# Products of zeros on TensorE in seven places where it waits

**Trace summary.** One profiled execution on the slowest core, in us unless ns is written; L12 is line 12 of the kernel. 1 busy time (PEld: TensorE's weight loads), 2 busy tenths in 40 slices (PEclk: granted clock), 3 DMA queues, 4 the chain that ended last, 5 costly groups with the idle time before them and its releaser, 6 DMA issues. The chain is left out here.

```text
span 1892.1 us, 30184 instructions
## 1 busy us (share of the span) xinstructions
PE 1802.4 (95%) x10570; PEld 1242.4 (66%) x10580; DVE 1070.0 (57%) x1854; ACT 910.9 (48%) x1938; POOL 694.6 (37%) x627
## 2 busy tenths in 40 slices
PE   6999999999999899999999999899998999999998
PEld 3333688888887555788888887423334677887776
DVE  6776444444445665444444445788864676556544
ACT  3677533333333566433333333468874456445431
POOL 5200466666665110466666664600001345211200
PEclk9799999999999999999999999999999999999999
DMA  4400344444440320354444440490001000000000
GB/s 127 123 1 1 86 121 117 113 112 112 112 102 16 87 81 2 98 125 101 117 116 113 116 123 1 108 181 4 1 1 23 1 1 2 1 1 1 1 12 12
DMA packets 137931, 121.77 MB, mean 64 GB/s; under 512 B 84545, under 2 KB 122905, under 8 KB 137593
## 3 DMA queue, kind: packets, MB, share of 16 engines
q1 hardware_dynamic: 137817, 120.24, 25.5%
HBM read 111.41 MB, written 8.65 MB: 63 GB/s over the span
## 5 line engine op out<-in xcount | busy, mean ns | idle before, releaser
L1418 DVE TENSOR_TENSOR e_inner_lo<-e_inner,e_inner_hi 128x512 fp32r<-128x512 f32 x192 | 244.1, 1271 | 379.2 <-ACT e_inner_hi L1381 379.0
L1404 POOL TENSOR_TENSOR e_wsilu<-e_silu,e_rw 128x512 f32<-128x512 f32 x192 | 262.0, 1364 | 204.3 <-ACT e_silu L1375 186.4
L1351 PE MATMUL psum<-e_x_hi,e_w_hi 128*128 128x512 f32 x768 | 302.5, 394 | 4.7 <-DVE e_inner L1426 4.7
L1351 PE MATMUL psum<-e_x_hi,e_w_lo 128*128 128x512 f32 x768 | 299.2, 390 | 0.0
L1351 PE MATMUL psum<-e_x_lo,e_w_hi 128*128 128x512 f32 x768 | 298.9, 389 | 0.0
L1375 ACT ACTIVATE e_silu<-psum 128x512 f32<-128x512 f32 x192 | 114.7, 597 | 342.6 <-PE psum L1351 342.6
L1413 POOL TENSOR_TENSOR e_w_lo<-e_raw,e_w_hi 128x384 fp32r<-128x384 f32 x180 | 221.1, 1229 | 133.5 <-ACT e_w_hi L1392 121.9
L1351 PEld LDWEIGHTS psum<-e_x_hi,e_w_hi 128*128 128x128 f32 x768 | 144.1, 188 | 44.6 <-DVE e_inner L1426 15.6
L1088 DVE TENSOR_REDUCE c_mx<-psum 128x1 f32<-128x1024 f32 x128 | 150.6, 1219 | 27.4 <-PE psum L957 26.9
L1351 PEld LDWEIGHTS psum<-e_x_hi,e_w_lo 128*128 128x128 f32 x768 | 144.2, 188 | 30.5
L1351 PEld LDWEIGHTS psum<-e_x_lo,e_w_hi 128*128 128x128 f32 x768 | 144.2, 188 | 29.1
(11 more groups left out here) (354 smaller groups left out, 3171.6 us busy)
## 6 DMA issues: line engine op xcount, KB each, us to landing
e_rw<-e_rw_dram SPq DMA_DIRECT2D x56, 384.0 KB, 5.1
e_rw<-e_rw_dram SPq DMA_DIRECT2D x56, 256.0 KB, 5.4
e_raw<-in_L_ffn_w_gate SPq DMA_DIRECT2D x64, 192.0 KB, 2.6
e_raw<-in_L_ffn_w_up SPq DMA_DIRECT2D x64, 192.0 KB, 2.6
e_raw<-in_L_ffn_w_down SPq DMA_DIRECT2D x32, 384.0 KB, 3.6
e_rw<-e_rw_dram SPq DMA_DIRECT2D x72, 128.0 KB, 4.7
e_rw<-e_rw_dram SPq DMA_DIRECT2D x16, 192.0 KB, 3.0
c_parts_dram<-c_part SPq DMA_DIRECT2D x8, 384.0 KB, 2.5
```

The source lines that it names most:

```text
L1351: last = nc.tensor.matmul(bank[u % 2][:], self.w[a][s][:, KC * which + k, j * P:(j + 1) * P], self.x[b][:, k, h * HALF:(h + 1) * HALF], st ...
L1404: self.core.nc.gpsimd.tensor_tensor(self.wsilu[:, u % 2, :], self.silu[:, u % 2, :], self.rw[s][:, j, h * HALF:(h + 1) * HALF], ALU.mult). ...
L1418: self.core.nc.vector.tensor_tensor(self.inner_parts[1][:, u % 3, :], self.inner[:, u % 2, :], self.inner_parts[0][:, u % 3, :], ALU.subtr ...
```

**Timings so far.**

| what | value |
|---|---|
| median of 3 runs | 1894.64 us |
| profiled execution, its time | 1893.86 us |
| its span in the trace | 1892.1 us, 30,184 instructions |
| busy: TensorE / VectorE / ScalarE / GpSimd | 95% / 57% / 48% / 37% |
| mean granted clock of TensorE | 0.986 |
| clock in 10 us windows from 30 us | 0.83, 0.68, 0.50, 0.96, 1.00, 0.66 |
| clock in 200-210 us | 0.83 |
| clock in 10 us windows from 640 us | 0.89, 0.94 |
| clock in 10 us windows from 1210 us | 0.72, 0.94, 0.75, 0.91 |
| clock in 1450-1460 and 1460-1470 us | 0.84, 0.99 |
| clock in all other windows | 1.00 |

**Reference program.**

```python
x = x + attn_a0(layernorm(x))   # 16 heads, 4 of keys, blocks of 128   (first attention)
x = x + experts(layernorm(x))   # 64 experts, 8 of them per row
x = x + attn_b0(layernorm(x))   # sliding window and sinks             (second attention)
x = x + experts(layernorm(x))   # the same weights
x = x + attn_a1(x)              # its own norm, 16 heads, rope, full   (third attention)
x = x + ffn(x_normed)           # router over 8 experts, shared part
x = x + latent_attn(x_normed)   # low-rank queries, keys and values
x = x + ffn(x_normed)
```

**Change tried.** It adds products of zeros at seven places of TensorE's stream: between the turns and the made stacks of the first attention (4, 4, 1 and 2), ahead of each of the 16 maxima of its first phase (2 each), ahead of its first rows (10), at the end of the first block (10), ahead of the turn of the rows that enters each pass over the experts (5), ahead of the last six maxima of the third attention's first phase (2 each), and behind the third attention, before the norm's turn (8). The first and the fourth place also wait for copies that empty the bank they write.

```diff
@@ First.tensor
-        for n in range(3):
-            self.a.turn(pe, n)
+        def zeros(count):
+
+            for _ in range(count):
+                core.nc.tensor.matmul(core.bank[3][:], core.zero_h[:, 0:P], core.zero_h[:], start=True, stop=True)
+
+        self.a.turn(pe, 0)
+        self.a.turn(pe, 1)
+        pe.wait_ge(core.ones_made, 2)
+        pe.wait_ge(self.a.copied, TT)
+        pe.wait_ge(self.a.v_copied, TT)
+        zeros(4)
+        self.a.turn(pe, 2)
+        zeros(4)
         for n in range(5):
             self.made.make(pe, self.a, n)
+            zeros({2: 1, 4: 2}.get(n, 0))
         pe.wait_ge(start.const_made, 1)
 
         def ahead(what, p, *more):
+            if (what, p, *more) == ("rows", 0, 0):
+                zeros(10)
             if what == "max" and p == 0:
                 n = QUART * more[0] + more[1]
+                zeros(2)
                 if n in (2, 3):
                     self.a.turn(pe, n + 1)
...
             self.made.make(pe, c, n)
+        pe.wait_ge(c.copied, TT)
+        zeros(10)
@@ First.layer_of_tensor
         out.turn(pe, r, 1, (4, 5), attend.ctxs)
         pe.wait_ge(self.start.const_made, Start.CONSTS)
+
+        for _ in range(5):
+            core.nc.tensor.matmul(core.bank[2][:], core.zero_h[:, 0:P], core.zero_h[:], start=True, stop=True)
         moe.turn_rows(pe, r, 0, 3)
@@ Second.tensor
+        def zeros(count):
+
+            for _ in range(count):
+                core.nc.tensor.matmul(core.bank[7][:], core.zero_h[:, 0:P], core.zero_h[:], start=True, stop=True)
+
         def ahead(what, p, *more):
+            if what == "max" and p == 0 and QUART * more[0] + more[1] >= 2 + TT:
+                zeros(2)
             if what == "max" and p == 0 and 2 <= QUART * more[0] + more[1] < 2 + TT:
...
         attend.tensor(pe, c.wait_stacked, hook, ahead)
+        zeros(8)
         norm.turn(pe, 1, 0, (0, 1))
```

More of the change, by code:

```diff
@@ L2429, in tensor @@
             self.made.make(pe, c, n)
+        pe.wait_ge(c.copied, TT)
+        zeros(10)
     def layer_of_tensor(self, pe, r, proj, ahead):
-        norm, out, moe, attend, early = self.norm, self.out, self.moe, self.attends[r], self.early[r]
+        core, norm, out, moe, attend, early = self.core, self.norm, self.out, self.moe, self.attends[r], self.early[r]
         E = self.EARLY
```

**Outcome.** Run time stayed within half a per cent, down by 0.31%.

The changed kernel took 1888.87 us (median of 9 runs, 1880.52 to 1890.13); the kernel before beside it took 1892.50 us (9 runs, 1891.64 to 1895.35). The ratio of the mean times is 0.9969, with a 95% interval of 0.9958 to 0.9980: 3.6 us between the medians, 5.9 us between the means. The profiled execution took 1888.94 us with a span of 1887.2 us, 4.9 us less than the span before, at a mean granted clock of 0.995 instead of 0.986.

The account below looks back on a forecast made before the run. TensorE, busy 95% of the span, was taken to set the end; -0.7 + 3.7 + 1 + 1.4 + 1.2 + 1.3 gave 7.9 us at best, 6.6 with other engines taking some: 1888 us expected, between 1883.5 and 1892.

Parts of the forecast that it names:

- The main cause: TensorE's stream: waits with little TensorE work precede half clock, some 25 us of lost clock; zeros in them keep it up.
- The first attention: First attention's zeros: 3.7 us gained in first rows, about 1 in made stacks, less an overrun of about 0.7.
- its first rows: First attention, 49 to 61 us: full clock gains about 3.7 us, limited by ScalarE's and VectorE's work there.
- the made stacks: First attention, 30 to 34 us, ahead of the maxima: zeros gain about 1 us.
- the overrun: First attention's first maxima: 32 zeros need 7 us against 3.6 us of waits, leaving about 0.7 us lost.
- The first expert entry: Entry into the first pass over the experts: zeros gain 1.4 us.
- The second expert entry: Entry into the second pass over the experts: full clock already, so nothing gained.
- The block's end and the third attention: Block's end counted 0, though ten zeros may hold its barrier up by 1.4 us; third attention's maxima and first rows gain 1.2.
- The norm: Norm behind the third attention: zeros gain 1.3 us.
- The way to slower: First maxima: half clock despite zeros, each costing 0.43 us, stretches them up to 10 us, about 1900 us; slower overall 0.05.

**Why the prediction was right on the time and wrong in some of its terms.**

- **The main cause.** TensorE is busy nearly all the time, and ran at half clock behind the waits; products of zeros in the waits were to keep it at full clock. That was right: the mean granted clock rose from 0.986 to 0.995, and in 50 to 60 us from 0.50 to 1.00. The same zeros at 4 columns instead of 512 gave nothing (1893.7 us beside 1893.4, ratio 1.0002), so it is the work in the waits that gains, through the clock: in 40 to 50 us it was 0.50 with the narrow zeros and 1.00 with the wide ones. The Trainium skill, page "TensorE: Matmul & The Clock Gate", section "What's actually happening", says that the array's clock is held down by default and that recent activity releases it; the wide and the narrow zeros agree with that.
- **The size.** 1888 us was predicted, and 1888.87 measured. That they are so near is partly luck. The forecast was a gain of 6.6 us from 1894.64 us, but the kernel before took 1892.50 us beside the changed one, and the gain was 3.6 us in the medians, 5.9 us in the means and 4.9 us in the two traces. Terms that were too small and losses that were not counted nearly cancelled.
- **The first attention** was to give 3.7 us in its first rows and 1 us in the made stacks (the products that lay out queries and keys ahead of the maxima), less 0.7 us by which the zeros overrun the maxima. The rows gave 4.1 us (from 1.22 us late to 2.87 us early), the overrun was 0.9 us (from 0.32 to 1.22 us late). The made stacks gave nothing, and this is the first step that failed. The clock there did rise (0.83 to 1.00 in 30 to 40 us), but from the first made stack to the next turn it took 7.01 us, where it had taken 6.92 (the lines are below). On that stretch TensorE follows other engines: the next turn waits for a result of VectorE that was there at 37.11 us before and at 37.44 now, as VectorE's two products with the sines ahead of it took 1.53 us instead of 0.71. The stage as a whole gave 3.0 us. With the zeros of this attention alone the kernel took 1889.3 us (ratio 0.9973), and with all others but these 1892.1 us (0.9990), so most of the gain is here. Without the 32 zeros at the maxima, the ten ahead of the rows ran at half clock in the one execution that was traced (4.40 us) and the stage had no gain there; the median of nine was 1889.6 us all the same, so it isn't shown that this happens each time. The made stacks and the next turn, with VectorE's products, in the kernel before:

```profile
30.25 4.45 PE L742 MATMUL psum<-a_part,m_pick_q 128*96 128x512 bf16 x12 [1.44 <-POOL a_part L636]
37.17 0.66 PE L609 MATMUL psum<-ident,a_qk 128*128 128x128 f32 x4 [0.45 <-DVE a_qk L590]
35.35 0.71 DVE L584 TENSOR_TENSOR a_moved<-a_qk,a_sin 128x160 f32<-128x160 f32 x2
```

and in the changed kernel:

```profile
30.48 2.40 PE L742 MATMUL psum<-a_part,m_pick_q 128*96 128x512 bf16 x9 [0.58 <-POOL a_part L636]
37.49 0.66 PE L609 MATMUL psum<-ident,a_qk 128*128 128x128 f32 x4
34.85 1.53 DVE L584 TENSOR_TENSOR a_moved<-a_qk,a_sin 128x160 f32<-128x160 f32 x2
```

- **The first expert entry** was to give 1.4 us and gave 1.7: the wait of 1.35 us for the router's weights is filled but for 0.19, and the 16 products behind it take 3.3 us where they took 4.8 (start of the first to start of the experts' first product). Before, and then changed:

```profile
203.81 0.77 PE L1314 MATMUL psum<-ident,xi 128*64 128x128 f32 x4 [1.35 <-DVE xi L1307]
204.38 5.17 PE L369 MATMUL psum<-xi,o_ctxT 128*128 128x256 f32 x16
...
200.92 0.63 PE L1314 MATMUL psum<-ident,xi 128*64 128x128 f32 x4 [0.19 <-DVE xi L1307]
201.39 3.62 PE L369 MATMUL psum<-xi,o_ctxT 128*128 128x256 f32 x16
```

- **The second expert entry** was to give nothing, having full clock already. It took 1.7 us: the second step that failed. It looked for a gain only, and set no price on the zeros. In the changed kernel's trace VectorE had written the router's weights there at 759.95 us, and TensorE came to this place at 762.16 us, so nothing was waited for and the zeros stood on the path; they cover only a later wait, for the copied contexts, which was 0.82 us long before. The larger part was half clock, which lay there in this trace and not in the one before. With the zeros taken away there, 1.0 us of the loss stayed with the half clock; the other 0.7 us was theirs.
- **The block's end and the third attention** were to give 0 and 1.2 us, and gave 1.9 together. The ten zeros hold up the second block's first weights by 0.2 us only, not by the 1.4 us that was feared (from the first stack to them 18.26 us, 18.02 before). The gain has two parts. From the stage's first rows on it took 167.76 us in all four traces with wide zeros, and without them 168.6 us twice, in both with half clock over the rows, and 168.06 us with zeros 4 columns wide: so 0.8 us (0.3 against the narrow zeros) of the predicted 1.2. Up to those rows it took 40.66 us instead of 41.76. The half clock behind the block's end, for which nothing had been counted, lasted 3.4 us instead of 6.8 there (3.4 us in three traces with wide zeros, none in the fourth, which took 39.18 us; 6.8 us in the three without). How much of these 1.1 us is owed to the zeros stays open: with the narrow zeros, too, that part took 40.63 us, as half clock of the same 6.8 us began 2.3 us earlier and fell more into the wait.
- **The norm** was to give 1.3 us and gave 1.6.
- **Not counted at all:** the second attention, which the change doesn't touch, took 0.7 us more, with longer half clock at 640 us. The two passes over the experts took 0.4 us more each, as they did in one other of seven traces, that with zeros 4 columns wide; the cause of that was not found. Together these 1.6 us nearly cancelled the terms that came out larger than predicted.
- **The way to slower,** half clock in the first maxima in spite of the zeros, was not seen: those windows stand at 1.00 in the trace, and the slowest of nine executions took 1890.13 us.

**What to carry to other kernels.**

Where TensorE sets the time, look at the granted clock in short windows. Half clock in work that nothing else bounds is worth filling the wait ahead of it with products that nobody reads, all the way through: a part of them can run at half clock itself and gain nothing, as it did in the one trace without the zeros at the maxima.
Put them only where the trace shows a wait at that very place and as long as they are. Two uses of the same helper can differ, as the two expert entries did: what fills a wait of 1.35 us in the first stands on the path in the second, where the result had been ready for 2.2 us already.

**What the runs showed of the hardware.**

The half clock doesn't come in the same places each time, even where a stage's instructions are the same. The changed kernel's nine executions have mean clocks from 0.993 (1890.1 us) to 0.999 (1880.5 us), a range of 9.6 us; 37 executions of the kernel before, beside the experiments, had 0.984 to 0.988 and a range of 3.5 us. One kernel had half clock at 1410 us that none of the other six traces shows. At the second expert entry it came in four traces of seven. These four are the ones with wide zeros at the first entry, some 550 us ahead, and one of them has no zeros at the second; no run shows whether that is chance. The Trainium skill, page "TensorE: Matmul & The Clock Gate", section "What's actually happening", says that the amount of work that a kernel does at half clock varies from run to run; the nine mean clocks from 0.993 to 0.999 agree. So a single trace of such a kernel can mislead by 1 to 2 us in a stage (the second attention, which no zeros touch, took 148.15 to 149.67 us), and what a place is worth is read from several.
